# Four transformer blocks in one kernel: the barrier between the first block and the others taken out, kernel 2 kept in HBM

**Trace summary.** One profiled execution on the slowest core, in us unless ns is written; L12 is line 12 of the kernel. 1 busy time (PEld: TensorE's weight loads), 2 busy tenths in 40 slices (PEclk: granted clock), 3 DMA queues, 4 the chain that ended last, 5 costly groups with the idle time before them and its releaser, 6 DMA issues.

```text
span 3291.1 us, 58740 instructions
## 1 busy us (share of the span) xinstructions
PE 2789.5 (85%) x21827; PEld 2204.7 (67%) x21827; DVE 2132.8 (65%) x6799; ACT 1855.4 (56%) x4759; POOL 1265.5 (38%) x1320
## 2 busy tenths in 40 slices
PE   4769999999999999996689876888768998589976
PEld 2348888888888888885367653667546675367754
DVE  4336666666666666664577676676776766766675
ACT  4644554454445544553467665676646766567664
POOL 2434443444334433442746105471044810357200
PEclk9999999999999999998789887998878999799996
DMA  1000000000000000001000000000000000000000
GB/s 30 1 1 1 1 1 1 1 1 1 1 1 1 1 1 1 1 1 61 13 1 1 1 3 10 3 1 1 1 10 4 1 1 1 10 4 1 1 1 7
DMA packets 18909, 15.83 MB, mean 5 GB/s; under 512 B 2880, under 2 KB 17344, under 8 KB 18624
## 3 DMA queue, kind: packets, MB, share of 16 engines
q1 hardware_dynamic: 18624, 12.07, 1.2%
HBM read 9.97 MB, written 2.10 MB: 4 GB/s over the span
## 4 chain that ended last, share of the span: by engine, by line
PE 29%; DVE 14%; ACT 5%; DMA 2%; POOL 1%; issue 1%; SPq 0%; DVEq 0%; POOLq 0%
PE psum L822 5%; DVE work L793 4%; PE psum L1221 3%; PE psum L1110 3%; PE psum L877 2%; PE psum L859 2%; PE psum L892 2%; PE psum L868 2%; PE psum L1230 2%; PE psum L1238 2%; ACT work L951 1%; PE psum L879 1%; DVE small L974 1%; PE psum L885 1%; DVE stream L734 1%
## 5 line engine op out<-in xcount | busy, mean ns | idle before, releaser
L626 POOL TENSOR_TENSOR a_turn<-a_turn,a_raw 128x544 f32<-128x544 f32 (+1 forms) x384 | 442.2, 1162 | 803.8 <-DVE a_raw L559 803.8
L410 PE MATMUL psum<-a_state 128*128 128x136 f32 x3072 | 412.3, 286 | 0.5 <-DVE a_state L565 0.5
L415 PE MATMUL psum<-a_raw 128*128 128x136 f32 x3072 | 405.8, 283 | 6.0 <-DVE a_raw L559 6.0
L415 PEld LDWEIGHTS psum<-a_raw 128*128 128x128 f32 x3072 | 373.7, 190 | 39.9 <-issue 28.1
L410 PEld LDWEIGHTS psum<-a_state 128*128 128x128 f32 x3072 | 379.8, 193 | 29.5 <-issue 28.5
L498 ACT ACTIVATE a_turn<-a_state 128x544 f32<-128x544 f32 (+1 forms) x320 | 181.4, 578 | 352.1 <-DVE a_state L565 350.5
L559 DVE SCALAR_TENSOR_TENSOR a_raw<-a_state,psum 128x544 f32<-128x544 f32 x384 | 275.2, 720 | 111.0 <-PE psum L410 106.6
L565 DVE SCALAR_TENSOR_TENSOR a_state<-psum,a_turn 128x544 f32<-128x544 f32 x320 | 230.0, 722 | 116.6 <-PE psum L415 67.3
L822 PE MATMUL psum<-b_wqkv,feat 128*128 128x512 f32 x384 | 218.6, 699 | 56.3 <-ACT work L908 50.3
L951 ACT ACTIVATE work<-work,small 128x128 f32<-128x128 f32 (+1 forms) x512 | 223.1, 510 | 36.5 <-DVE small L1009 35.7
L764 POOL TENSOR_TENSOR x<-x,stream 128x256 f32<-128x256 f32 x64 | 46.8, 732 | 484.9 <-DVE stream L734 484.9
(11 more groups left out here) (241 smaller groups left out, 6353.2 us busy)
## 6 DMA issues: line engine op xcount, KB each, us to landing
stream<-in_x SPq DMA_DIRECT2D x4, 512.0 KB, 6.4
x<-in_x SPq DMA_DIRECT2D x16, 128.0 KB, 2.1
out<-x SPq DMA_DIRECT2D x16, 128.0 KB, 1.8
b_wqkv<-in_b_wqkv SPq DMA_DIRECT2D x2, 768.0 KB, 5.0
f_w<-in_f_w SPq DMA_DIRECT2D x2, 341.0 KB, 5.7
b_rope<-in_b_rope SPq DMA_DIRECT2D x2, 256.0 KB, 4.3
b_wo<-in_b_wo SPq DMA_DIRECT2D x2, 256.0 KB, 5.6
d_w<-in_d_w SPq DMA_DIRECT2D x2, 256.0 KB, 3.3
```

The costliest lines, as they stand in the source:

```text
L410: mm = pe.matmul(out_of(j), st[:, j, 0:P], st[:, j, :], start=True, stop=True)
L415: mm = pe.matmul(out_of(j), diff[:, j, 0:P], diff[:, j, :], start=True, stop=True)
L626: pool.tensor_tensor(lin[:, :, columns], part[:, :, columns], diff[:, :, columns], ALU.subtract).then_inc(*did("pool.lin"))
```

**Timings so far.**

| what | value |
|---|---|
| time, median of 3 runs | 3295.2 us (3294.69 to 3299.05) |
| the profiled execution's own time | 3292.4 us |
| its span | 3291.1 us |
| TensorE matmul busy | 2789.5 us (85%) |
| VectorE busy | 2132.8 us (65%) |
| ScalarE busy | 1855.4 us (56%) |
| GpSimd busy | 1265.5 us (38%) |
| mean granted TensorE clock | 0.933 of full speed |
| moved by DMA | 15.83 MB |

**Reference program.**

```python
# block 1: Nystrom attention, 16 heads of 8, 128 landmarks (pairs of tokens)
kernel_1 = softmax(Q @ K_lm.T); kernel_2 = softmax(Q_lm @ K_lm.T); kernel_3 = softmax(Q_lm @ K.T)
V_ = kernel_2.T / max(sum(kernel_2, axis=-2))      # one maximum over ALL sequences and heads
for _ in range(6):
    KV = kernel_2 @ V_
    V_ = 0.25 * V_ @ (13 * I - KV @ (15 * I - KV @ (7 * I - KV)))
X = (kernel_1 @ V_) @ (kernel_3 @ V)
# block 2: two layers of local attention (8 heads of 64, window 64) and a gated forward part
# block 3: causal attention with a bias, 16 heads of 8
# block 4: 8 experts of rank 64, the two best per token
# around the blocks: normalise, add x, normalise
```

**Change tried.**

- Kernel 2 is written to a tensor in HBM in the first part: 32 stores of 512 KB, each awaited by GpSimd before it writes the lane's buffer again. In the second part 256 KB for four heads are read back, two groups ahead; 64 such loads.
- All buffers live through the whole kernel. Those of the first and second part are views of the third part's (`work`, `q_turn`, `k_turn`, `c_values`), and all weights and tables are loaded at the start.
- The barrier behind the second part is gone, and with it the second interleaving: each lane's program is the second part followed by the third, one interleaving for both, with starts 0, 6, 12, 18. The barrier between the first and second parts stays.
- The result is stored from the stream's tile `here`; the next x is loaded without waiting for that store, and GpSimd, which adds x, waits for it; VectorE waits for the lane's own block 1.
- The activation table set for log and exp is chosen before the first part.

```diff
-def interleave(programs, stagger):
-    left = [[programs[n], n * stagger] for n in range(len(programs))]
+def interleave(programs, starts):
+    left = [list(entry) for entry in zip(programs, starts)]
...
+        kern2_dram = nc.dram_tensor("kern2", [n_seq, P, HEADS_A, P], F32, kind="Internal").ap()
...
-            kern2 = sb(a, "kern2", [P, n_seq * HEADS_A, P])
...
+        whole = [w[:, :, :].rearrange("p n c -> p (n c)") for w in work]
+        raw = [w[:, 0:8 * P].rearrange("p (r m) -> p r m", r=8) for w in whole]
+        turn = [w[:, 8 * P:8 * P + 8 * MW] for w in whole]
+        state = [w[:, 8 * P + 8 * MW:8 * P + 12 * MW].rearrange("p (j c) -> p j c", j=4) for w in whole]
...
+        kern_buf = [[t[:, 2 * n:2 * n + 2, :].rearrange("p c t -> p (c t)").rearrange("p (j m) -> p j m", j=4) for n in range(2)]
+                    for t in k_turn]
+        v_ext = c_values
...
+        act.preload_act_table_set(LOG_AND_EXP)
...
         def pool_kern2(lane):
...
                 for g in range(0, QUADS, 2):
                     yield
+                    if stored[lane].count:
+                        pool.wait_ge(*stored[lane].all())
                     for h in range(2):
-                            h0 = HEADS_A * b + 4 * (g + h)
                         pool.wait_ge(*at(f"dve.inv{h}"))
-                            pool.tensor_tensor(kern2[:, h0:h0 + 4, :], exps[h], ...)
+                        pool.tensor_tensor(kern_buf[lane][h], exps[h], ...)
+                    sp.wait_ge(*at("pool.kern1"))
+                    sp.dma_start(kern2_dram[b, :, 4 * g:4 * g + 8, :], k_turn[lane]...).then_inc(*stored[lane].one())
...
+        for lane in range(LANES):
+            if stored[lane].count:
+                sp.wait_ge(*stored[lane].all())
+
+        def load_kern2(lane, b, g):
+            a, first = g % 2, 2 * (g // 2)
+            heads = kern2_dram[b, :, 8 * a:8 * a + 8, :].rearrange("p (k j) m -> p k j m", k=2)
+            sp.dma_start(kern_buf[lane][g % 2].rearrange("p (k j) m -> p k j m", k=2),
+                         heads[:, :, first:first + 2, :]).then_inc(*kern_in[lane][g % 2].one())
...
         def pe_nystrom(lane):
...
-                        kern = lambda j: kern2[:, HEADS_A * b + head_of(g, j), :]
+                    kern = lambda j: kern_buf[lane][g % 2][:, j, :]
...
+                    pe.wait_ge(*kern_in[lane][g % 2].all())
                     for j in range(4):
                         mm = pe.transpose(b1[:, j * P:(j + 1) * P], kern(j), ident[:, :])
...
                     mm.then_inc(*did("pe.row"))
+                    after = (b, g + 2) if g < QUADS - 2 else (a_of[lane][n + 1], g + 2 - QUADS) if b != a_of[lane][-1] else None
+                    if after:
+                        sp.wait_ge(*at("pe.row"))
+                        load_kern2(lane, *after)
...
         def dve_nystrom(lane):
...
+                    if g == QUADS - 1:
+                        a_done[b] = at("dve.written")
...
-            interleave([(pe_nystrom(n), dve_nystrom(n), act_nystrom(n), pool_nystrom(n)) for n in range(min(LANES, n_seq))], 6)
-
-        nc.all_engine_barrier()
...
         def pool_residual(lane, x, here, again):
             did, at = seq.of(lane)
             yield
+            pool.wait_ge(*x_in[lane].all())
             pool.wait_ge(*at("dve.scaled"))
-            pool.tensor_tensor(x, x, here, ALU.add).then_inc(*did("pool.x"))
+            pool.tensor_tensor(x if again else here, x, here, ALU.add).then_inc(*did("pool.x"))
...
         def dve_sequences(lane):
...
-                dve.wait_ge(*x_in[lane].all())
+                dve.wait_ge(*a_done[b])
...
                 sp.wait_ge(*at("pool.x"))
-                sp.dma_start(out_dram[:, TPS * b:TPS * b + TPS, :], x).then_inc(*x_out[lane].one())
+                sp.dma_start(out_dram[:, TPS * b:TPS * b + TPS, :], here).then_inc(*x_out[lane].one())
                 if b + LANES < n_seq:
                     after = b + LANES
-                    sp.wait_ge(*x_out[lane].all())
                     sp.dma_start(x, x_dram[:, TPS * after:TPS * after + TPS, :]).then_inc(*x_in[lane].one())
...
-        interleave([(pe_sequences(n), dve_sequences(n), act_sequences(n), pool_sequences(n)) for n in range(min(LANES, n_seq))], 6)
+        interleave([(one_after_another(pe_nystrom(n), pe_sequences(n)), one_after_another(dve_nystrom(n), dve_sequences(n)),
+                     one_after_another(act_nystrom(n), act_sequences(n)), one_after_another(pool_nystrom(n), pool_sequences(n)))
+                    for n in range(LANES)], (0, 6, 12, 18))
```

More of the change, by code:

```diff
@@ new lines, in bass_four_blocks @@
+        stats, moments, deviation, rstd = (raw[n].rearrange("p r m -> p (r m)")[:, 0:n_tiles * w].rearrange(
+            "p (t s) -> p t s", s=w) for n, w in enumerate((6, 2, 1, 1)))
+        root_scale = 1.0 / math.sqrt(math.sqrt(HD_A))
+        ident_load, a_load = Loads(nc, top, "load_ident"), Loads(nc, top, "load_a")
+        sp.dma_start(ident[:, :], io["ident"]).then_inc(*ident_load.one())
+        x_load = []
+        for g in range(0, n_tiles, TG):
+            x_load.append(Loads(nc, top, f"load_x{g}"))
+            sp.dma_start(stream[:, g:g + TG, :], x_dram[:, g:g + TG, :]).then_inc(*x_load[-1].one())
@@ L671, in bass_four_blocks @@
+        for dst, src in ((wq[:, :], "a_wq"), (wk[:, :], "a_wk"), (wv[:, :], "a_wv"), (bq[:, :], "a_bq"),
+                         (bk[:, :], "a_bk"), (bv[:, :], "a_bv"), (pick[:, :], "pick")):
+            sp.dma_start(dst, io[src]).then_inc(*a_load.one())
         x_in = [Loads(nc, top, f"load_x_lane{n}") for n in range(LANES)]
@@ L674, in bass_four_blocks @@
         cd_load = Loads(nc, top, "load_cd")
-        for n in range(min(LANES, n_seq)):
-            sp.dma_start(x_buf[n][:, :, :], x_dram[:, TPS * n:TPS * n + TPS, :]).then_inc(*x_in[n].one())
+        for lane, b in ((lane, b_of[lane][0]) for lane in range(LANES) if b_of[lane]):
+            sp.dma_start(x_buf[lane][:, :, :], x_dram[:, TPS * b:TPS * b + TPS, :]).then_inc(*x_in[lane].one())
         sp.dma_start(band[:, :], io["b_band"]).then_inc(*b_load[0].one())
@@ L697, in bass_four_blocks, with norm_step @@
-        for engine in (pe, act, dve, pool):
-            engine.wait_ge(zeroed, 2)
-        act.preload_act_table_set(LOG_AND_EXP)
-        seq = Signals(nc, top, "seq")
-        head_of = lambda g, j: 8 * (g % 2) + 4 * (j // 2) + 2 * (g // 2) + j % 2
+        norm_dve = top.enter_context(nc.semaphore("norm_dve"))
+        norm_act = top.enter_context(nc.semaphore("norm_act"))
+        n_norm = [0]
+        def norm_step():
+            n_norm[0] += 1
+            return norm_dve, 1
+        dve.memset(ones[:, :], 1.0)
@@ new lines, in bass_four_blocks @@
+        dve.wait_ge(*a_load.all())
+        dve.tensor_scalar(bq[:, :], bq[:, :], root_scale, None, ALU.mult)
+        dve.tensor_scalar(bk[:, :], bk[:, :], root_scale, None, ALU.mult).then_inc(*norm_step())
+        pe.wait_ge(*ident_load.all())
+        pe.wait_ge(norm_dve, n_norm[0])
+        act.wait_ge(norm_dve, n_norm[0])
+        act.preload_act_table_set(LOG_AND_EXP)
+        pool.wait_ge(*a_load.all())
+        pool.wait_ge(norm_dve, n_norm[0])
+        one = Signals(nc, top, "kern2")
@@ new lines, in bass_four_blocks, with pe_kern2 @@
+        stored = [Loads(nc, top, f"store_kern2_lane{n}") for n in range(LANES)]
+        colmax_done = []
+        def pe_kern2(lane):
+            did, at = one.of(lane)
+            b0 = psum[:, 2 * lane, :]
+            apart = state[lane][:, :, 0:P]
+            exps = (turn[lane][:, 0:4 * P].rearrange("p (j m) -> p j m", j=4), raw[lane][:, 4:8, :])
+            for b in range(lane, n_seq, LANES):
+                if b >= LANES:
+                    pe.wait_ge(*at("dve.colmax1"))
+                for i in range(TPS):
+                    mm = pe.transpose(b0[:, i * P:(i + 1) * P], stream[:, TPS * b + i, :], ident[:, :])
+                mm.then_inc(*did("pe.turned"))
+                yield
+                yield
+                pe.wait_ge(*at("dve.summed"))
+                pe.matmul(b0[:, 0:P], wq[:, :], raw[lane][:, 0, :], start=True, stop=True)
+                pe.matmul(b0[:, P:2 * P], wk[:, :], raw[lane][:, 0, :], start=True, stop=True).then_inc(*did("pe.projected"))
+                yield
+                for g in range(0, QUADS, 2):
+                    if g == 0:
+                        pe.wait_ge(*at("act.k_lm"))
+                        pe.wait_ge(*at("pool.apart"))
+                    for h in range(2):
+                        if g:
+                            pe.wait_ge(*at(f"dve.colmax{h}"))
+                        rows = slice(32 * (g + h), 32 * (g + h) + 32)
+                        pe.matmul(psum[:, 2 * lane + h, :], q_lm[lane][rows, :], apart[rows, :, :], start=True,
+                                  stop=True).then_inc(*did(f"pe.scored{h}"))
+                    yield
+                    yield
+                    for h in range(2):
```

(203 more changed lines are left out.)

753 lines of the change are left out of this document (248 added, 505 removed).

**Effect.** Faster: a run takes 2.3% less time than it did.

The changed kernel takes 3221.6 us (median of 5 runs, 3220.3 to 3222.5) where the kernel before takes 3296.8 us (5 runs, 3294.7 to 3299.3). The ratio is 0.9771, with a 95% interval of 0.9757 to 0.9785: 75 us or 2.3% faster. The profiled execution has a span of 3219.2 us against 3291.1 us, 72 us less.

The account below looks back on a forecast made before the run. Around the second barrier the kernel was taken to be bound by nothing but the change of parts. Boundary, turn between sequences and kernel 2 traffic: 3295 - 42 - 25 + 5 = 3233 us, range 3190 to 3268.

Parts of the forecast that it names:

- the boundary: Around the barrier between second and third part: lanes drain, loads land, lanes refill; nearly all of it back, 42 us.
- the traffic of kernel 2: First and second part: 16.8 MB out and in again, mostly hidden; GpSimd waits and later first fill cost 5 us.
- the chance of 0.93: Whole kernel: the probability given to faster, beside same 0.03 and slower 0.04.
- 16 us lost: Boundary gap, 1540 to 1560 us: TensorE busy 3.7 us, about 16 us lost against the rates beside it.
- The turn between two sequences of a lane: Third part: VectorE's 39.4 us in 13 waits for x, behind store and load in series, go; 25 us gained.
- strongest way to a slower kernel: GpSimd's queue stops all lanes 2.5 us at each of 32 stores, mixed rounds return half the gap: about 3329 us.
- The clock: TensorE: granted clock fell to 0.51 where it idled, so fewer gaps should not lower it; no time put down.

**Why the prediction was right.**

The forecast was 3233 us between 3190 and 3268; 3221.6 us were measured. It was a sum of three terms, minus 42, minus 25 and plus 5. Each is judged here. The mechanisms hold. The forecast gained 62 us where 75 were measured; 5 of the missing 13 us lie at the boundary and 5 in the traffic of kernel 2. If "faster" means by 2% or more, the chance of 0.93 did not follow from the sum: 3233 us is 1.9% below 3295 us, and only what the sum missed made it 2.3%.

**The main cause: the boundary between the second and the third part, 47 us.** The forecast gave 42 us, from TensorE's busy time in stretches of 20 and 40 us against its steady rates. One step of that working does not come out: for 1540 to 1560 us it counted 16 us lost, where 3.7 us busy against 18.8 or 16.5 gives 15 or 13. In the profiles the first result leaves 47.4 us earlier (1924.8 instead of 1972.2 us), though up to 1500 us the two kernels keep the same time. The forecast was right that nearly all of the gap comes back: the third part's first transposes begin 52 us earlier, at 1519.6 us, while the last lane of the second part works until 1573.6 us. It left open what share each cause has, and the experiments settle it. With only the barrier put back the kernel took 3244.8 us, 23 more than the kernel after, or 27 by each one's distance to the kernel before beside it. In the profiles it is 27.7 us at the first of the 16 results and 24.1 at the 13th, with which the last four begin. That is the lanes draining one by one and filling again. With the loads of weights and tables moved behind that barrier as well it took 3264.9 us, another 20 (21.9 at the first result, of which 4.4 arose before its barrier opened and 17.5 behind it). In the kernel before, VectorE begins the third part only when the weights of both layers of local attention are there: SyncE issues load after load for 12.6 us until it comes to the last of these, which lands 6.4 us later. VectorE waits 16.1 us for them, in series with the drain. Neither cost hid in the other: 27.7 and 17.5 us sum to 45.2, with 47.4 us to be explained at the first result. The forecast of this term was 5 us too little.

**The turn between two sequences of a lane, 24 to 27 us.** Before, VectorE waited for x behind a store and a load in series, 39.4 us in 13 waits (one of them, 1.2 us, at the boundary), and the forecast took 25 us of it as time of the kernel. From the first to the 13th result the kernel after takes 23.8 us less. Undone by itself the turn cost 27.2 us in that stretch (3254.5 us for the whole kernel; 7 us of its delay lie before the first turn and are not explained). The two kernels with the barrier put back, which keep the new turn, take 27.4 and 27.3 us less than the kernel before in that stretch. The discount was right, though it was estimated and not worked out: of VectorE's 39 to 41 us of standing still about 60 to 70% reach the end; the rest, so I read it, is covered by matmuls of other lanes that TensorE can still do. With VectorE still waiting for x but the store out of the way, 25.5 us of waits cost only 11.1 us. So taking the store out of the series won 16.1 us and handing the wait to GpSimd on top of that 11.1, each from one profiled execution. The wait handed to GpSimd with the store still in series was not tried.

The Trainium skill, "DMA: Bandwidth & Descriptors", section "Anatomy of one DMA", gives a DMA issued from GpSimd a fixed part of about 2.0 us plus its bytes at 436 GB/s. By this 128 KB would take 2.3 us (an estimate). The trace has 1.8 us for the store and 2.0 to 3.3 for the load, issued from SyncE. A store of 512 KB took 2.6 us here, so four times the bytes cost 0.8 us more. A buffer of 128 KB that is stored and filled again in series thus pays twice for a time that depends little on its size.

**The traffic of kernel 2, forecast at 5 us, cost nothing that shows.** 16.8 MB are stored and as many loaded, a store of 512 KB lands in 2.6 us and a load of 256 KB in 2.9, each well before its buffer is needed. The first part ends at 203.2 us (before 203.8), and 1480 to 1500 us show the same 18.77 us of TensorE. The forecast's strongest way to a slower kernel, GpSimd standing 2.5 us at each of 32 stores, did not happen at all: GpSimd has no wait for a store. The 5 us were put down without being worked out: the forecast only set a mean rate, 16.8 MB in 170 us, against 191 GB/s taken from many loads in a row. What counts is whether one store lands before its own buffer is written again. The 32 stores are issued between 38.0 and 203.1 us, eight per lane, so a lane's follow each other by some 20 us, and 2.6 us fit in well.

**The clock.** TensorE's granted clock had been expected not to fall. In the gap it did rise, from 0.51 between 1540 and 1560 us to 0.86. The mean over the span is 0.927 against 0.933, but the records of the first part spoil it (see the last section). The durations show that a little of the gain is clock. TensorE's busy time is 7.6 us less for the same 21827 matmuls. The first 48 matmuls of the projection to q, k and v, all within 90 us of the start of the third part, took 32.1 us before and 26.8 us after. Here are four of them in the kernel before, at a granted clock of 0.50 (the 1.2 GHz level), and four in the kernel after, at 1.00 (2.4 GHz):

```profile
1592.72 3.75 PE L822 MATMUL psum<-b_wqkv,feat 128*128 128x512 f32 x4 [0.95 <-ACT feat L786]
...
1522.44 1.88 PE L841 MATMUL psum<-b_wqkv,feat 128*128 128x512 f32 x4
```

So some 5 of the 47 us at the boundary may be matmuls that no longer run at the lower level; no run separates this from drain and refill.

So the 75 us are 47 at the boundary and 24 in the turns, 71.2 us at the 13th result. Split by the kernels with the barrier put back it is 44 and 27. The difference between the two profiled spans is 71.9 us, and the rest is within the spread of the runs.

**What to carry to other kernels.**

A barrier between two parts that several lanes walk through costs more than the wait at it: the drain of the one part, the refill of the next and everything issued between stand in series, and each is a term that the stretches of the profile show. Keeping buffers alive over the boundary may need memory; here 128 KB per partition went to HBM and back at no cost that shows, because each transfer landed long before its buffer was needed. When an engine that serves all lanes waits for one lane's DMA, look first at what the DMA itself is queued behind, then move the wait to the engine that needs the data.

**What the runs showed of the hardware.**

The granted clock in the records need not be what the matmuls ran at. In the first part the kernel before has 1.00 between 150 and 180 us:

```profile
150.00:180.00 30.00, 21.27 (x136) 10.05 (x137) 11.53 (x38) 18.00 (x96) 15.22 (x15) 1.00 0.00 1
```

and the kernel after has 0.50, with the same 21.27 us of TensorE for as many matmuls:

```profile
150.00:180.00 30.00, 21.27 (x135) 9.38 (x133) 11.21 (x38) 18.15 (x98) 15.22 (x15) 0.50 0.26 106
```

The durations decide, and they say that the 1.00 is wrong. A transpose of a 128x128 block of the stream took 421 ns on average between 100 and 196 us, in the kernel before (L206) as in the kernel after (L258). The same transpose in the third part (L777) took 449 ns on average at 1591 us, where the granted clock is 0.50, and 272 ns at best in the whole of it:

```profile
L206 PE MATMUL psum<-ident,stream 128*128 128x128 f32 x14 | 4.4, 421 | 0.0
...
L258 PE MATMUL psum<-ident,stream 128*128 128x128 f32 x14 | 4.4, 421 | 0.0
...
L777 PE MATMUL psum<-ident,stream 128*128 128x128 f32 x2 | 0.7, 449 | 2.7 <-DVE stream L734 2.7
```

So in both kernels TensorE ran at the 1.2 GHz level in that stretch, whatever the record said. The Trainium skill, "TensorE: Matmul & The Clock Gate", section "Seeing it yourself", warns that the records of the clock have been seen to be unreliable on this chip; these rows agree.

The clock also differs between executions at one and the same place: with the third part coming in at 1514 us the same sixteen matmuls took 2.12 us in the kernel after, and 3.35 us with a granted clock of 0.83 in the one in which VectorE also waited for x. The four runs of the latter lie between 3227.8 and 3238.8 us; how much of that spread is the clock is not shown.
